# Self attention of a decoder block in four groups of four heads, from maxima to sums

### What is the reference?

```
x = x + self_attention(layernorm(x))            # 16 heads, causal softmax
x = x + cross_attention(ctx_768, layernorm(x))  # 4 heads, keys: context and tokens, masked
x = x + experts(layernorm(x))                   # top 2 of 8, capacity 768
```

### Which lines change?

Maxima, their transfer, scores and sums go in four groups of ten units (four heads). A group's maxima take 8 cross steps; its scores begin 3 steps after its maxima are turned, beside the maxima of the next group. The first maximum stands at 0.3 instead of 4.0, and 10 score units stand behind the cross steps instead of 20. Context statistics and norm move into the opening, ahead of the query transposes and behind the values; the context's transposes move to 1.6.

```diff
-    opening += [("l_v", 1), ("l_ss", 7), ("l_qT", 0), ("s_v", 0)]
+    opening += [("l_v", 1), ("l_ss", 7), ("sc_stats", 0), ("l_qT", 0), ("s_v", 0), ("sc_norm", 0)]
...
-    for k, name in enumerate(("sc_stats", "sc_norm", "sc_T")):
-        put(CONTEXT_AT + CONTEXT_PACE * k, name)
-    for i in range(NSU):
-        put(MAX_AT + i * MAX_PACE, "s_max", i)
-    put(MAX_AT + NSU * MAX_PACE, "s_maxT")
-    scores_at = [SCORES_AT + i * SCORES_PACE if i < IN_CROSS else NXU + (i - IN_CROSS) * LATE_PACE for i in range(NSU)]
-    scores_at = [x + i // 10 * (SUMS_LAG + 0.2) for i, x in enumerate(scores_at)]
-    for i in range(NSU):
-        put(scores_at[i], "s_scores", i)
-    for k in range(H // HEADS_UP):
-        put(scores_at[10 * k + 9] + SUMS_LAG, "s_sums", k)
-        put(scores_at[10 * k + 9] + SUMS_LAG + HEAD_LAG, "s_head", k)
+    put(CONTEXT_AT, "sc_T")
+    for k in range(NGROUP):
+        first = MAX_AT + k * GROUP_PACE
+        for i in range(GROUP):
+            put(first + i * GROUP_PACE / GROUP, "s_max", GROUP * k + i)
+        put(first + GROUP_PACE, "s_maxT", k)
+        first += GROUP_PACE + SCORES_LAG
+        pace = (GROUP_PACE - SUMS_LAG) / GROUP
+        for i in range(GROUP):
+            put(first + i * pace, "s_scores", GROUP * k + i)
+        put(first + (GROUP - 1) * pace + SUMS_LAG, "s_sums", k)
+        put(first + (GROUP - 1) * pace + SUMS_LAG + HEAD_LAG, "s_head", k)
...
-CONTEXT_AT, CONTEXT_PACE = 0.6, 1.5
-MAX_AT, MAX_PACE = 4.0, 0.42
-SCORES_AT, SCORES_PACE, SUMS_LAG = 23.5, 0.5, 0.8
-IN_CROSS, LATE_PACE = 20, 0.7
+CONTEXT_AT = 1.6
+MAX_AT, GROUP_PACE, SCORES_LAG, SUMS_LAG = 0.3, 8.0, 3.0, 0.8
...
-                        sp.dma_start(scratch["maxima"], nmaxT[:]).then_inc(max_out.sem, 16)
-                        sp.wait_ge(max_out.sem, max_out.of(sec.s, 16))
-                        sp.dma_start(stack[0][MAXROW:MAXROW + 1, :, :], scratch["maxima"]
-                                     .rearrange("(a h t) p -> a h (t p)", a=1, h=H)).then_inc(max_in.sem, 16)
+                        h0 = i * HEADS_UP
+                        mine = scratch["maxima"][h0 * T:(h0 + HEADS_UP) * T, :]
+                        sp.dma_start(mine, nmaxT[:]).then_inc(max_out.sem, 16)
+                        sp.wait_ge(max_out.sem, max_out.of(sec.s, 16 * (i + 1)))
+                        sp.dma_start(stack[0][MAXROW:MAXROW + 1, h0:h0 + HEADS_UP, :],
+                                     mine.rearrange("(a h t) p -> a h (t p)", a=1, h=HEADS_UP)).then_inc(max_in.sem, 16)
...
-                        if i == 0:
-                            pe.wait_ge(max_in.sem, max_in.of(sec.s, 16))
+                        if i % GROUP == 0:
+                            pe.wait_ge(max_in.sem, max_in.of(sec.s, 16 * (i // GROUP + 1)))
```

More of the change, by code:

```diff
@@ L47 @@
 NSU = H // 2 * 5
+GROUP = 10
+NGROUP = NSU // GROUP
 AHEAD = 2
@@ L256, in attention_and_routing @@
         key_bias = sb("key_bias", [P, KT])
-        nmax_pad = sb("nmax", [P, P])
-        nmax = nmax_pad[:, 0:H * T].rearrange("p (h t) -> p h t", h=H)
-        nmaxT = sb("nmaxT", [H * T, P], BF16)
+        nmax_pad = sb("nmax", [P, NGROUP, HEAD_ROWS])
+        nmax = nmax_pad[:, :, 0:HEADS_UP * T].rearrange("p g (h t) -> p g h t", h=HEADS_UP)
+        nmaxT = sb("nmaxT", [HEADS_UP * T, P], BF16)
         pr_s = sb("pr_s", [P, NPS, S])
@@ L315, in attention_and_routing @@
         stacked = C_("parts_stacked", 2 * NPART * 16)
-        max_out, max_in = C_("maxima_stored", 16), C_("maxima_placed", 16)
+        max_out, max_in = C_("maxima_stored", NGROUP * 16), C_("maxima_placed", NGROUP * 16)
         used = {"s": C_("self_probs_used", H), "x": C_("cross_probs_used", 2 * NXU, 1)}
@@ L705, in _ @@
                     elif name == "s_maxT":
-                        whole("s_max", NSU - 1)
-                        turn(bank()[:, 0:P], nmax_pad[:], ident[:]).then_inc(g_ready.sem, 1)
+                        whole("s_max", GROUP * i + GROUP - 1)
+                        turn(bank()[0:HEAD_ROWS, 0:P], nmax_pad[:, i, :], ident[:]).then_inc(g_ready.sem, 1)
                     elif name == "s_scores":
@@ L933, in largest @@
                 def largest(src, h, q, at_=0):
-                    return V.tensor_reduce(nmax[:, h, q:q + 1], src[:, at_:at_ + (q + 1) * P], AX.X, ALU.max,
+                    return V.tensor_reduce(nmax[:, h // HEADS_UP, h % HEADS_UP, q:q + 1], src[:, at_:at_ + (q + 1) * P], AX.X, ALU.max,
                                            negate=True)
@@ L1001, in _ @@
                     elif name == "s_maxT":
-                        V.tensor_copy(nmaxT[:], took()[0:H * T, 0:P]).then_inc(g_taken.sem, 1)
+                        src = took()
+                        if i:
+                            dve.wait_ge(max_out.sem, max_out.of(sec.s, 16 * i))
+                        V.tensor_copy(nmaxT[:], src[0:HEADS_UP * T, 0:P]).then_inc(g_taken.sem, 1)
                     elif name == "s_sums":
```

### Where does the old version spend its time?

One profiled execution on the slowest core, in us unless ns is written; L12 is line 12 of the kernel. 1 busy time (PEld: TensorE's weight loads), 2 busy tenths in 40 slices (PEclk: granted clock), 3 DMA queues, 4 the chain that ended last, 5 costly groups with the idle time before them and its releaser, 6 DMA issues. The chain is left out here.

```text
span 2335.0 us, 30153 instructions
## 1 busy us (share of the span) xinstructions
PE 1990.7 (85%) x10098; PEld 1115.6 (48%) x10098; DVE 1125.5 (48%) x2344; ACT 778.3 (33%) x1210; POOL 382.2 (16%) x387
## 2 busy tenths in 40 slices
PE   3679998999899899989998999899899489999910
PEld 2246335534553563356335534553562357767710
DVE  6615854684467448545854684466435301001012
ACT  0033352345244424523352345235336031231200
POOL 1004002300330032024002300330130100000056
PEclk9589998999899999989998999899999689999965
DMA  7405101500150034005101600150000033214035
GB/s 226 44 1 99 14 1 58 82 1 10 58 73 2 17 80 44 1 29 98 15 1 58 82 1 10 53 67 2 13 4 1 13 104 131 86 44 148 13 114 169
DMA packets 112388, 120.82 MB, mean 52 GB/s; under 512 B 9584, under 2 KB 106577, under 8 KB 112248
## 3 DMA queue, kind: packets, MB, share of 16 engines
q1 hardware_dynamic: 87232, 86.87, 18.5%
q10 hardware_dynamic: 18880, 17.48, 2.3%
q0 software_dynamic: 6144, 14.67, 2.0%
HBM read 79.04 MB, written 42.07 MB: 52 GB/s over the span
## 5 line engine op out<-in xcount | busy, mean ns | idle before, releaser
L584 ACT ACTIVATE pr_x<-psum,key_bias,k_inv 128x512 f32<-128x512 f32 x416 | 299.4, 775 | 351.2 <-PE psum L790 340.1
L1058 DVE TENSOR_TENSOR xn_x<-xn_x,pr_x 128x1024 f32<-128x1024 f32 x240 | 292.9, 1220 | 70.2 <-ACT pr_x L584 67.7
L790 PE MATMUL psum<-qT,xk 64*128 64x512 f32 x1088 | 318.5, 654 | 3.0 <-ACT pr_x L584 1.9
L801 PE MATMUL psum<-pr_x,xv 128*64 128x512 f32 x1088 | 298.3, 628 | 0.0
L935 DVE TENSOR_REDUCE nmax<-psum 128x1 f32<-128x512 f32 (+3 forms) x512 | 221.5, 485 | 71.8 <-PE psum L670 70.0
L568 ACT ACTIVATE pr_s<-psum 128x512 f32<-128x512 f32 x320 | 171.3, 608 | 195.2 <-PE psum L677 195.1
L1302 DVE TENSOR_TENSOR oe<-psum,b 128x512 f32<-128x512 f32 x24 | 16.6, 692 | 314.2 <-PE psum L1277 314.2
L1265 PE MATMUL psum<-xeT,w 128*128 128x384 f32 x512 | 167.2, 489 | 0.0
L1277 PE MATMUL psum<-w,hT 128*128 128x256 f32 x768 | 166.4, 379 | 0.0
L669 PE MATMUL psum<-k_stack,q_stack 96*128 96x512 bf16 (+3 forms) x512 | 137.4, 329 | 29.4 <-DMA k_stack<-parts 13.1
L461 POOL TENSOR_TENSOR inv_r<-var_r,minus_half 128x4 f32<-128x4 f32 x8 | 8.1, 1007 | 916.9 <-DVE var_r L911 916.9
(11 more groups left out here) (210 smaller groups left out, 2721.5 us busy)
## 6 DMA issues: line engine op xcount, KB each, us to landing
w<-in_L_ffn_w SPq DMA_DIRECT2D x16, 1024.0 KB, 6.7
parts<-pr_s SPq DMA_DIRECT2D x48, 256.0 KB, 2.1
q_stack<-parts SPq DMA_DIRECT2D x48, 256.0 KB, 9.0
k_stack<-parts SPq DMA_DIRECT2D x48, 256.0 KB, 19.3
cb<-in_ctx SPq DMA_DIRECT2D x8, 1152.0 KB
expert_in<-xn_x ACTq DMA_DIRECT2D x12, 512.0 KB, 9.2
xe<-expert_in SPq DMA_DIRECT2D x8, 768.0 KB, 6.4
expert_out<-oe ACTq DMA_DIRECT2D x8, 768.0 KB, 3.7
```

The costliest lines, as they stand in the source:

```text
L584: nc.scalar.activation(pr_x[:, (2 * i + hh) % NPX, :], SX(k - 2 + hh), ACT.Exp, bias=bias, scale=k_inv[:, j * XH + h:j * XH + h + 1]).then ...
L790: mm(dst, xk[lo:lo + XD, hp, j * P:(j + 1) * P], qT[lo:lo + XD, hp, :], start=True, stop=True, tile_position=(lo, 0)).then_inc(s_ready.sem, 1)
L801: mm(O["x"][lo:lo + XD, :], xv[:, j, 2 * hp + hh, :], pr_x[:, (2 * i + hh) % NPX, :], start=j == 0, stop=j == KT - 1, tile_position=(0, lo ...
L1058: V.tensor_tensor(added, both_heads(i - 1) if j == 1 else added, both_heads(i), ALU.add).then_inc(tiles_added.sem, 1)
```

### What were the times without the change?

| what | value |
|---|---|
| profiled execution | 2336.78 us |
| its span | 2335.0 us |
| TensorE matmul (PE) busy | 1990.7 us, 85% |
| TensorE weight load (PEld) busy | 1115.6 us, 48% |
| VectorE (DVE) busy | 1125.5 us, 48% |
| ScalarE (ACT) busy | 778.3 us, 33% |
| GpSimd (POOL) busy | 382.2 us, 16% |
| mean granted TensorE clock | 0.915 |

### What was predicted before the run?

TensorE was taken to set the pace, busy nearly throughout the cross stretch. Net +9 us a turn, times 7, is +63; with -7 for the first section, 2396 us, range 2358 to 2430.

### Did it help?

The kernel now needs 3.0% more time.

The changed kernel took 2407.5 us (2403.4 to 2409.4) against 2337.1 us: a ratio of 1.0301, 95% interval 1.0275 to 1.0326, about 70 us slower. The profiled execution's span is 2407.3 us against 2335.0, with 1987.2 us of TensorE matmul time against 1990.7: TensorE was not busy for longer, and the time went into waits. The mean granted clock fell from 0.915 to 0.901.

The account below looks back on a forecast made before the run.

Parts of the forecast that it names:

- Work moved into the cross steps costs its full length, and tail and maxima give it back: Cross stretch: ten score units, sums and head +7 us, three transposes +1; VectorE waits -3, behind the router -5.
- the 5 us of the tail: Behind the router: the last group's sums and the path over sumT fall away, -5 us a turn.
- the 3 us: Cross stretch: evenly spread maxima remove some 3 us of TensorE's waits for VectorE a turn.
- The delayed qT: Opening of a turn: context statistics run ahead of qT on VectorE, so the values' matmuls start 4 to 5 us later.
- The opening as a whole, +9 us a turn: Opening: TensorE stands for the stacks until about 679 us, cross units and transposes follow; same point about 9 us later.
- The first section, -7 us: Before the turns: it overlaps its transfer, but its context transposes leave the wait for the stacks; taken as -7 us.
- The other side that the prediction named: Whole kernel: first section saves 15 us, tails 8 each, stalls hide, 2315 us; faster by over 0.5% given 0.09.

### Why was the prediction right: the sign, the cause and the range hold, the opening is dearer than its term and the rest of a turn cheaper?

The main cause: the change asks for the first maximum of a turn before the stacked queries and keys of its scores, which come through DRAM, have landed. So TensorE stands 7.86 us for them in the turn traced in detail (848.22 to 1077.13 us; 52.3 us in all seven turns), and then works at a slow clock (0.53 in the 6 us behind that wait). With the changed opening alone, without any groups, the kernel took 2407.9 us, against 2336.1 us for the kernel before in the same series of runs; with the groups and the old opening it took 2318.2 us. With nothing but the first maximum put back to its old place (its groups then a little denser, 7.075 steps each instead of 8), the changed kernel fell from 2407.5 to 2331.9 us.

**Work moved into the cross steps costs its full length, and tail and maxima give it back: right in kind, too dear in the sum.** The prediction reckoned 7 us for ten score units, sums and head in the cross steps, 1 us for three more transposes, 3 us back from VectorE and 5 us back behind the router: zero a turn. With the groups alone, a little denser, a turn took 218.9 us against 218.5. In the changed kernel more came back. The tail, from the end of the last cross sums (1034.8 us) to the start of the next turn (1077.1), is 42.3 us; before, in the same turn, it was 46.6 (995.4 to 1042.05). So the 5 us of the tail measured 4.3 (4.1 to 6.2 in four turns). The stretch from the sums of the eighth cross step to the end of the last ones, before and after:

```profile
911.42:995.38 83.96, 80.77 (x423) 28.06 (x421) 55.05 (x85) 45.19 (x68) 0.00 (x0) 0.96 0.01 1
951.85:1034.75 82.90, 82.90 (x495) 31.15 (x493) 56.13 (x89) 51.99 (x79) 0.00 (x0) 1.00 0.01 2
```

It holds the moved work now and is still 1.1 us shorter. TensorE stood idle for 3.2 us of it before (1.9 of them for VectorE's maxima) and never does now, so the 3 us came. Over the run the waits of the maxima for VectorE, those of weight loads counted in, were 106.1 us before, 24.2 with the denser groups alone and 6.8 in the changed kernel. The prediction did not see that it is also a matter of the clock: it took 1.00 up to the end of the cross heads, but before the granted clock fell to 0.75 and 0.69 in the two 6 us windows from 942.65, and a cross step there took 2.08 + 1.97 us; in the windows of the same step in the changed kernel (from 981.93) it is 1.00. Not every turn gains this (0.86 in two windows of the turn before), and no run tests it alone.

**The delayed qT: right as a wait, and rightly not added to the stall behind it.** 4 to 5 us were forecast ahead of the values, and 4.63 came. With the context's statistics, which hold up qT on VectorE, moved behind the values the kernel took 2408.6 us, no less: the wait for the stacks grew from 7.86 to 14.46 us. TensorE has to stand until the same transfer ends, whatever it waited for before. With the first maximum put back late, qT does count: a turn took 221.4 us with the statistics ahead of qT, and 218.9 with statistics and norm among the cross steps.

**The opening as a whole, +9 us a turn: undersized.** A turn grew by 230.3 - 218.9 = 11.4 us with the groups (the pace of the groups differs too) and by 227.3 - 218.5 = 8.8 without. The opening's own delay is read at one step behind all its transposes, the sums of the eighth cross step, before and after, in the same turn:

```profile
911.42 1.08 PE L801 MATMUL psum<-pr_x,xv 128*64 128x512 f32 x4
951.85 1.08 PE L803 MATMUL psum<-pr_x,xv 128*64 128x512 f32 x4
```

They start 87.8 us behind the start of the turn (823.64) and 103.6 us behind it (848.22). Of these 15.8 us, 0.5 are that more maxima stand ahead; so the opening costs 15.3 us (14.4 to 16.1 in three other turns), not 9. Two terms were too small. The prediction let TensorE stand until about 679 us, 73.9 us behind the start of that turn (605.15); the first maximum came 77.7 us behind the start of its turn (925.87), 3.8 us later. And it took the three cross units behind the wait at 2.1 us each and the transposes at 6 us, the price at full clock. The trace shows 2.08 + 1.98 us for the halves of the first one instead of 1.13 + 1.08 (start to start 3.92 instead of 2.07), and 1.71 instead of 1.09 us for the first eight context transposes, at a granted clock of 0.53. An estimate from these rows: 1.9 + 0.6 = 2.5 us more. 9 + 3.8 + 2.5 is 15.3.

**The first section, -7 us: right in kind.** The profile gives -10.2. It is two effects. With the groups alone the section ended 17.9 us earlier, since maxima, transfers and scores overlap there with no cross steps to fill TensorE. The opening takes part of it back, and alone it makes the section 10.2 us longer: before, the context's transposes ran at 62.98 and 67.02 us, while the stacks were on their way, and the first maximum at 83.45; now TensorE stands 34.46 us up to the first maximum at 82.98, and the transposes come behind it.

The sum was 7 x 9 - 7 = 56 us, or 2396 us; the measured one is 7 x 11.8 - 10.2 = 72 us. That it came so near is partly luck. In the turn traced, 15.8 us up to the eighth cross step, less 1.1 us in the stretch behind it and 4.3 us in the tail, make 10.4 us, and the turn grew by 10.5 (11.8 over seven turns, single ones 10.5 to 13.5). So the opening was taken some 6 us too low, and the rest of the turn, taken as zero, gave 10.5 - 15.3, or 4.8 us, back (1.3 to 5.3 in four turns). The other side that the prediction named, 15 us from the first section, 8 from each tail and stalls that hide, for 2315 us, failed on the stalls.

### What carries over to other kernels?

A step placed earlier in an engine's order moves its wait earlier too: before moving it, look in the trace for when its input lands and which work now fills that time, because all of it goes behind the wait. Judge a pipelining by the sections that have no other work to fill the gaps (17.9 us came from the first section here, nothing from turns in which TensorE was already full), and test its schedule apart from its grouping: here the grouping was worth -18 us and the places that came with it +89 (+72 without the groups, so the two do not simply add). Where an engine waits later for a transfer anyway, removing a wait ahead of it gives nothing.

### What was not expected of the hardware?

The waits cost more than their length. Around TensorE's wait of 4.63 us for qT the granted clock was 0.70 to 0.73 in the 6 us windows, and the same 16 matmuls of the values took 5.73 us instead of 3.72; for the wait of 7.86 us for the stacks the windows show 0.62 and 0.53, and the first cross step behind it ran at about half speed; the window from 932.22 is at 1.00 again. In the tail the emptier TensorE waited 4.21 us for the router's choice, and the 28 small matmuls of the places behind it took 5.97 us from the first start to the next work's, instead of 4.47 in a turn of the kernel before. The Trainium skill, "TensorE: Matmul & The Clock Gate", section "HAM oscillation — how this bites in real kernels", says that waits for a DMA between bursts of matmuls let the gate throttle the clock again, so that the next burst starts slow; this trace agrees, with 0.53 of the clock behind the wait for the stacks.
